# One core, gated cross-attention and a mixture of experts: where the turn of the max rows, the gate's turn back, two weight scans, the ranks and a weight split stand in the order of work

### Which function is being tuned?

```python
x = x + tanh(g_xattn) * attention(layernorm(x), ctx, ctx)
x = x + tanh(g_ffn) * moe(layernorm(x))

# attention(q, k, v): no projection of q, k, v
scores = einsum('bhqd,bhkd->bhqk', qh, kh) / sqrt(16)
scores = where(abs(i - j) > 64, -inf, scores)
y = softmax(scores) @ vh;  return y @ W_proj.T + b_proj

# moe(x): E = 8, K = 2
topk_scores, topk_idx = top_k(einsum('btd,ed->bte', x, Wg), 2)
h = silu(x @ W1[e].T) * (x @ W2[e].T);  expert_out = h @ W3[e].T
out = sum over the two chosen experts of softmax(topk_scores) * expert_out
```

### Which lines change?

Seven edits, all of order, places and waits. The row maxima of batches 2 and 3 are turned at step 14 of the batch before, not 13. The scans at steps 2 and 4 of batch 1 are at 4 and 6. For batches 0 and 1 the gate's turn back (`gback`) is written to PM and not to PT[1], so that the turn of q of batch 3 (`qturn`) waits for ScalarE's copy of the gate (`gate`) and no longer for VectorE's copy of its turn back. Their ranks come one step later, the gates and the send with them. One `whigh` of the last list is left for the rest at its end. Twelve 512-column products that nobody reads are put ahead of TensorE's wait for the scattered rows (`sent`).

```diff
-SCAN_UNIT = ((8, ..., 15), (2, 4, 12, 13, 14, 15), (2, 4, 6, 7, 9, 10, 11, 12, 13, 14))
+SCAN_UNIT = ((8, ..., 15), (4, 6, 12, 13, 14, 15), (2, 4, 6, 7, 9, 10, 11, 12, 13, 14))
...
-            if b + 1 < B and v == 13:
+            if b + 1 < B and v == (13 if b == 0 else 14):
                 steps.append(("mturn", b + 1))
...
-            "high", "high", "low", ("proj", b, 0), ("ln2", b, 0), ("proj", b, 1), "high", ("xn2", b, 0), ("ln2", b, 1),
+            "high", "high", "low", ("proj", b, 0), ("ln2", b, 0), ("proj", b, 1), ("xn2", b, 0), ("ln2", b, 1),
...
-             [("gate", b, 1)], [("gback", b, 1), ("top2", b, 0)], [("rank", b, 0), ("ediff", b, 0)], [("gates", b, 0), ("send", b, 0)]]
+             [("gate", b, 1)], [("gback", b, 1), ("top2", b, 0)], [("ediff", b, 0)], [("rank", b, 0)], [("gates", b, 0), ("send", b, 0)]]
...
-            turns["pturn", b, 1] = turns["gturn", b, 0] = turns["gate", b, 1] = turns["gback", b, 1] = PT[1]
+            turns["pturn", b, 1] = turns["gturn", b, 0] = turns["gate", b, 1] = PT[1]
...
                         pe.wait_ge(ts_ready, freed["gturn", b - 3, 1])
-                        pe.wait_ge(pm_free, freed["gback", b - 3, 1])
+                        pe.wait_ge(ts_ready, freed["gate", b - 3, 1])
...
                     pe.wait_ge(ts_ready, freed[("gate",) + step[1:]])
+                    if step not in tail:
+                        pm_take(step)
                     nc.tensor.transpose(bank_of(step)[:, 2 * P:2 * P + n], GX[0:n, :], ident[0:n, 0:n]).then_inc(pm_full, 1)
...
             first = [expert(j) for j in range(3)]
+            keep_warm(12)
             pe.wait_ge(sent, 16 * NT * TOPK)
             keep_warm(8)
```

More of the change, by code:

```diff
@@ L143, in constants @@
     return c, np.ascontiguousarray(cb), pad
-SCAN_UNIT = ((8, 9, 10, 11, 12, 13, 14, 15), (2, 4, 12, 13, 14, 15), (2, 4, 6, 7, 9, 10, 11, 12, 13, 14))
+SCAN_UNIT = ((8, 9, 10, 11, 12, 13, 14, 15), (4, 6, 12, 13, 14, 15), (2, 4, 6, 7, 9, 10, 11, 12, 13, 14))
 SCANS = [(b, v) for b, units in enumerate(SCAN_UNIT) for v in units]
@@ L554, in _ @@
                     sp.wait_ge(ts_ready, freed["gturn", B - 3, 1])
-                    sp.wait_ge(pm_free, freed["gback", B - 3, 1])
+                    sp.wait_ge(ts_ready, freed["gate", B - 3, 1])
                     for i in STAGED[4:PLACES]:
```

### What did one profiled run look like?

How to read it: one execution, slowest core, us unless ns; L and a number is a source line. 1 busy time by engine, 2 the same in 40 slices (tenths; PEclk the granted TensorE clock), 3 DMA queues, 4 the chain that set the end, 5 groups by cost and what they waited for, 6 DMA issues and landing times.

```text
span 438.3 us, 9830 instructions
## 1 busy us (share of the span) xinstructions
PE 360.9 (82%) x3278; PEld 194.4 (44%) x3279; DVE 289.6 (66%) x660; ACT 191.1 (44%) x330; POOL 131.3 (30%) x106
## 2 busy tenths in 40 slices
PE   2686989798676998879768644999999999999980
PEld 1243455366343575436344421455554455554540
DVE  4877788948778669865997789555445455454540
ACT  2001653453632546356887624344444444434430
POOL 1042160001105402150204652022543334443353
PEclk9798798999988899899988955999999999999997
DMA  6996899269206948320435725379977777878663
GB/s 187 233 255 176 235 381 333 70 177 407 105 24 195 280 120 286 110 92 2 144 96 159 264 86 154 76 130 148 147 138 131 139 135 132 143 134 139 110 110 36
DMA packets 101850, 70.35 MB, mean 161 GB/s; under 512 B 72287, under 2 KB 93087, under 8 KB 101663
## 3 DMA queue, kind: packets, MB, share of 16 engines
q1 hardware_dynamic: 87414, 57.37, 49.0%
q0 software_dynamic: 7584, 10.92, 13.7%
q10 hardware_dynamic: 6812, 1.55, 2.2%
HBM read 30.26 MB, written 13.42 MB: 100 GB/s over the span
## 4 chain that ended last, share of the span: by engine, by line
PE 55%; DVE 23%; DMA 10%; issue 3%; SPq 3%; ACT 2%; POOL 2%; POOLq 1%; ACTq 0%; DVEq 0%
PE PT L1447 12%; PE PS L1447 11%; DVE MX L990 7%; PE PK L1329 4%; PE PY L1458 4%; PE PM L1458 4%; PE PK L1334 3%; DVE MXW L1054 3%; PE PY L1350 3%; PE PS L1294 2%; DMA VA<-w 2%; SPq L498 2%; PE PY L1460 2%; PE PM L1460 2%; DMA QS<-MT 2%
## 5 line engine op out<-in xcount | busy, mean ns | idle before, releaser
L805 ACT ACTIVATE PR<-PK 128x384 f32<-128x384 f32 (+1 forms) x128 | 66.7, 544 | 85.7 <-PE PK L1334 84.8
L749 POOL DMA_INDIRECT out<-PR,XG x39 | 60.5, 1551 | 105.6 <-DMA out<-PR,XG 60.2
L990 DVE TENSOR_REDUCE MX<-PS 128x3 f32<-128x480 f32 (+1 forms) x84 | 48.2, 597 | 16.9 <-PE PS L1294 16.2
L1329 PE MATMUL PK<-CB 128*128 128x384 bf16 (+1 forms) x128 | 50.6, 396 | 5.5 <-DMA QS<-MT 2.8
L1334 PE MATMUL PK<-QS,KS 99*128 99x192 bf16 (+1 forms) x256 | 50.5, 282 | 0.0
L871 ACT ACTIVATE VA<-VA 128x512 f16<-128x512 f32 x39 | 24.6, 630 | 56.7 <-DVE VA L1196 56.7
L1199 DVE TENSOR_TENSOR VA<-VA 128x512 f16<-128x512 f32 x39 | 27.0, 692 | 27.2 <-ACT VA L871 25.8
L1350 PE MATMUL PY<-PR,VA 128*32 128x192 f32 (+1 forms) x512 | 39.9, 379 | 0.6 <-ACT PR L805 0.6
L735 POOL DMA_INDIRECT xs<-XR,POS x24 | 26.2, 1092 | 44.0 <-DVE XR L1170 37.7
L1334 PEld LDWEIGHTS PK<-QS,KS 99*128 99x128 bf16 x256 | 27.1, 106 | 16.0 <-issue 5.3
L1294 PE MATMUL PS<-KS,QS 96*32 96x160 bf16 (+2 forms) x896 | 31.7, 237 | 0.0
(11 more groups left out here) (228 smaller groups left out, 645.7 us busy)
## 6 DMA issues: line engine op xcount, KB each, us to landing
W1S<-w SPq DMA_DIRECT2D x24, 512.0 KB, 6.6
QS<-PART SPq DMA_DIRECT2D x42, 128.0 KB, 2.8
KS<-PART SPq DMA_DIRECT2D x36, 128.0 KB, 3.0
PART<-w SPq DMA_DIRECT2D x6, 512.0 KB, 5.3
X<-x SPq DMA_DIRECT2D x4, 512.0 KB, 8.2
W1S<-ctx_t SPq DMA_DIRECT2D x4, 512.0 KB, 7.0
C<-ctx_in SPq DMA_DIRECT2D x4, 512.0 KB, 7.6
C<-w SPq DMA_DIRECT2D x4, 512.0 KB, 4.0
```

Source lines behind the costliest of these rows:

```text
L749: pool.indirect_dma_start(out[:, :], bass.IndirectOffsetOnAxis(XG[:, j, 0:1].bitcast(U32), 0), YO[:, j % 4, :], None, compute_op=ALU.add). ...
L805: nc.scalar.activation(PR[:, n % P_BUFS, 2 * pair:2 * pair + 2, 0:w], PK[pair][:, 0:2 * w].rearrange("p (h q) -> p h q", h=2), ACT.Exp).th ...
L990: nc.vector.tensor_reduce(MX[:, b % 2, t, heads.start:heads.stop:DB], max_bank(i)[0][:, 0:nh * BAND].rearrange("p (h c) -> p h c", h=nh), ...
L1329: nc.tensor.matmul(bank_, ident_b, CB[:, C_MT + c0:C_MT + c0 + w].unsqueeze(1).to_broadcast([P, 2, w]), start=True, stop=False, skip_group ...
```

### How long did it take before?

| what | before |
|---|---|
| median of 3 runs | 437.29 us |
| the profiled execution: its own time, its span | 440.45 us, 438.3 us |
| busy: PE, DVE, ACT, POOL | 360.9, 289.6, 191.1, 131.3 us |
| share of the chain that ended last: PE, DVE, DMA | 55%, 23%, 10% |
| granted TensorE clock, mean of the span | 0.915 |

### What was expected?

The VectorE-TensorE chain up to 245 us, with DMAs at batch changes, was taken to set when 39 fixed-pace expert tiles start. Terms -1.6 + 1.7 - 0.5 - 1.6 = -2.0 us gave 435.3 us, range 431.0 to 438.5.

### Did it help?

Change in run time: +1.4%.

The changed kernel takes 443.78 us (median of 4 runs, 442.68 to 445.40) against 438.27 us before (4 runs, 434.64 to 440.05): the ratio is 1.0144, with a 95% interval of 1.0095 to 1.0193. It is slower by some 1.4%, where the prediction had 435.3 us and a range up to 438.5.

The account below looks back on a forecast made before the run.

Parts of the forecast that it names:

- The step that failed: Turn of max rows at step 14: some 0.5 us later at batches 2 and 3, 0.6 for lower clock; +1.7 us.
- The rows' DMA: Transfer that batch 2's first product waits for; VectorE's copy behind one more scan makes it some 0.5 us later.
- The turn of q: Batch 3: without the wait for VectorE's copy it follows the normalised rows, ready about 1.3 us sooner; 1.6 us off.
- a scan of 1.22 us put ahead of it at step 6: Scan that waited for weights leaves the chain, TensorE's projections fill the same time, scan returns at step 6: 0.
- The split taken off ScalarE's way: On ScalarE's way to the gate, without the split: 0.5 us off.
- The unread products ahead of the expert part: Expert start: clock raised sooner gains 1.2 us and a little of 3.59; 1.6 off, less if they overrun the wait.
- The strongest way to the other side: Slower, near 441 us, if both batch starts ran at the lower clock and twelve products overran the scatter's landing.
- the -3.7 us: Terms outside the max rows' turn: turn of q -1.6, split -0.5, unread products -1.6 us.

### Why was the prediction wrong?

**The main cause.** The turn of the max rows at step 14 makes the kernel slower, because batches 2 and 3 then begin at TensorE's lower clock. With the turn put back to step 13, and all else of the change kept, the ratio to the kernel before is 0.9975; with the turn at step 14 alone it is 1.0199; and with the whole change, and unread products added that keep TensorE busy in the two waits it is 0.9992, where the change as made has 1.0144. The last of these leaves the rows about as late as they were: 2.5 us of the changed kernel's delay at batch 2 is still there in its trace, between the issue of the rows' DMA and the next turn of Y (TensorE's transpose of the attention's output for one group of heads). So the loss goes through the clock, and not through the late rows alone. One kernel doesn't fit this in size: with one weight scan of batch 1 put behind the turn's copy, both starts still ran at 1.2 GHz in the trace and took as long together (7.03 and 7.96 us, against 6.09 and 8.85), and yet the ratio was 1.0037 and not 1.0144. So how much of the time each slow start costs in the end is open.

**The step that failed** is the sum's term for that turn: some 0.5 us later at batch 2 and the same at batch 3, "with 0.6 more where TensorE, idle later, starts batch 2 at a lower clock". That makes 1.7 us in all. The mechanism was named, its size was wrong. From the issue of the rows' DMA on, the changed kernel's trace lost 12.88 - 8.59 = 4.29 us to batch 2's next turn of Y, and 12.41 - 9.72 = 2.69 us to batch 3's next turn of the projection's rows: 7.0 us for the 1.7. Of these the clock cost 6.09 - 4.25 = 1.84 us in batch 2 and 8.85 - 6.16 = 2.69 us in batch 3, together 4.5 us for the 0.6 set down, which was for batch 2 alone; the other 2.4 us are a longer DMA. The prediction set nothing down for the end of the 3.48 us that TensorE stood idle before the turn. That idle time was worth keeping: the two steps behind it ran at 1.2 GHz (0.50 granted from 139 to 145 us) during the DMA's flight, where nothing waited for them, and the clock was on its way back (0.74 from 145 to 146 us, then 1.00) when the rows landed. The change put one of them ahead of the turn, had the other done 0.4 us after the DMA's issue, and left TensorE idle for 6.40 us; in batch 3, where the clock had not fallen before, it left 3.17 us. Both stand right before products that the chain runs through. The Trainium skill ("TensorE: Matmul & The Clock Gate", section "Loop structure matters more than you think") sets products behind a long DMA wait, which run cold, against dense products with the DMA overlapped. This trace agrees on the first, with 0.50 granted from 147 to 151 us behind the wait of 6.40 us.

**The rows' DMA.** Taken as a fixed flight, it was not one. Although it was issued 1.24 us earlier than before, it took 6.79 us to the first product and not 4.34. In the changed kernel VectorE scans a weight block ahead of the turn's copy, and the load that follows each scan is issued sooner: two loads of 512 KB stood in front of the rows where one did. With the turn alone moved there were two as well, and it took 6.53 us. With that scan put behind the turn it took 5.93 us, and the kernel's ratio was 1.0037. So what stands ahead of the rows seems to be a part of it, on one trace each; the rest is open, since with the turn back at step 13 one load stood ahead too and it took 4.58 us. The Trainium skill ("DMA: Bandwidth & Descriptors", section "Issuing engines are not separate DMA queues") says that DMAs issued by different engines run on the same 16 DMA engines and interleave. The traces agree in so far as the rows, issued by ScalarE, took 3.56 us with no load of SyncE ahead (batch 3), 4.34 and 4.58 us with one, and 6.53 and 6.79 us with two, the 5.93 us above aside.

**The turn of q.** Its wait for VectorE's copy of the gate's turn back was to go, for 1.6 us; 2.4 to 3.2 us came, less 1.25 for a scan put ahead of it. From the first normalised row to the k split's first operation it took 10.14 us before (118.16 to 128.30) and 6.90 after (119.41 to 126.31), 3.2 us less; but that first row came 1.25 us later, with a scan of 1.22 us put ahead of it at step 6, for which the prediction had 0. Some 0.6 us of the 3.2 are rank work that now stands behind the split; in the three other kernels with this edit the stretch took 7.7 us. The net gain reached the rows' DMA, issued 1.24 us earlier with one more scan of 1.2 us in front of it, and went into TensorE's idle time behind it.

**The ranks, for which the sum had no term.** The change also puts the ranks of batches 0 and 1 one step later. With that, TensorE's idle of 2.12 us before their first product in batch 2 (179.05 us in the trace before) is gone, and the stretch between the two turns of Y around it takes 8.63 us and not 11.33. That is 2.7 us for which nothing was set down, and it hid part of the loss. It is not all the edit's: with the turn of the max rows alone moved, the idle of 2.12 us is there too, but the clock stays at 1.00 behind it, where it is 0.50 from 180 to 183 us in the trace before, and the stretch takes 9.87 us. The edit was not tried alone.

**The split taken off ScalarE's way.** As predicted, 0.5 us: from the first add of the last projection to the copy of the gate it is 254.40 - 246.92 = 7.48 us, before 251.68 - 243.74 = 7.94.

**The unread products ahead of the expert part.** 1.6 us were set down; by the estimate below 0.4 came. TensorE reached them late, at 269.84 us, 2.3 us before the scattered rows were there, so the twenty ended 4.4 us after that landing, where eight alone take 3.59. By the durations of the trace before, eight products of 3.59 and a first expert of 3.83 us behind 272.12 us would have ended at 279.54 us; the first expert's twelve end at 279.10.

**The strongest way to the other side** was named rightly: both batch starts at the lower clock, and the twelve products past the landing. It was given near 441 us, outside the range that was stated; the median is 443.78. With the turn put back to step 13 the other six edits come to 0.9975, a gain of at most 0.8% by its interval, and the -3.7 us (0.85%) that the prediction gave them lie just past that edge.

**How much was given back.** In the two traces the changed kernel was 0.53 us behind at a turn of Y near 106 us, before the rows of batch 2; it was 4.81 us behind at batch 3's turn of the projection's rows, 3.18 at the last projection's add, and 2.42 at the end of the first expert's products. The timed runs differ by more, 5.5 us in the medians of four runs each; against the 25 later runs of the kernel before (439.91 us) the changed kernel's 443.78 us would be 0.9% slower, not 1.4%. Which of these best shows the part given back is not settled.

### What carries over to other kernels?

Before an engine's idle time is taken out, look at what runs behind it. Here the work that ran while a DMA was in flight hid the flight and brought the clock up for what followed, and moving it ahead of the DMA's issue turned it into a longer wait with a slow start behind. When a transfer that a stage's start waits for must stay where it is, fill that wait with unread products into a free bank and see if the time comes back; here it did. And look at which loads a moved copy lets go ahead of its own DMA.

### What did the runs show that was not expected?

The same max rows, with one weight load issued 1.6 to 1.8 us ahead of them and the next about 1 us behind, took 4.58 us in one kernel (the turn back at step 13) and 5.93 us in another (the turn at step 14, one scan put behind it), from issue to the first product; no trace says why.

With the turn back at step 13 the idle of 3.97 us before it also lowers the clock (0.50 from 138 to 140 us), and batch 2 doesn't suffer: it is 1.00 again from 141 us, two microseconds ahead of its first product. In batch 3 of that kernel the clock stays at 0.50 until 192 us, and TensorE comes to the first product at 191.82 us without a wait for the rows, so there the slow steps set the start; what that costs was not tried.

The runs of that kernel spread over 9 us (434.26 to 443.33), twice as wide as with the scan put behind the turn (438.57 to 442.25). One part of such spread shows in the traces: from one turn of Y to the next in batch 0, ahead of all the edits, three traces take 13.38 us, with a granted clock of 1.00 from 68 to 72 us, and the other three 14.85 to 15.38 us, with 0.50 to 0.77. The traces of the kernel before and of the changed one are both among the slower three. And one and the same idle of 2.12 us in batch 2, before the ranks, was followed by a clock of 0.50 in the trace before and of 1.00 in the kernel with the turn alone moved. What decides it was not tried.
